# A convolution with the sequences as weights in column tiles and the Toeplitz matrices streaming

**Trace summary.** One profiled execution on the slowest core, in us unless ns is written; L12 is line 12 of the kernel. 1 busy time (PEld: TensorE's weight loads), 2 busy tenths in 40 slices (PEclk: granted clock), 3 DMA queues, 4 the chain that ended last, 5 costly groups with the idle time before them and its releaser, 6 DMA issues. The chain is left out here.

```text
span 2838.7 us, 37986 instructions
## 1 busy us (share of the span) xinstructions
PE 2449.6 (86%) x10966; PEld 1411.7 (50%) x10966; DVE 1540.6 (54%) x3871; ACT 1035.8 (36%) x2115; POOL 1224.5 (43%) x1144
## 2 busy tenths in 40 slices
PE   4998799999999978886989996999999966666685
PEld 3887444444444445554447875444444433334533
DVE  5897322222222279995348885232222269994375
ACT  2555222222222246652235552222222246663061
POOL 4870244444444465551450001444444456663331
PEclk9999699999999989996999996999999987776595
DMA  7000000000000030000310000111111100002201
GB/s 188 1 2 0 22 25 26 26 26 26 26 23 26 15 95 1 0 0 2 89 30 1 0 0 3 44 34 33 30 33 33 30 1 1 0 0 60 59 0 30
DMA packets 67331, 73.88 MB, mean 26 GB/s; under 512 B 13809, under 2 KB 40187, under 8 KB 67227
## 3 DMA queue, kind: packets, MB, share of 16 engines
q1 hardware_dynamic: 59012, 64.89, 8.2%
q10 hardware_dynamic: 8191, 7.91, 1.1%
q0 software_dynamic: 48, 0.13, 0.0%
HBM read 70.29 MB, written 2.62 MB: 26 GB/s over the span
## 5 line engine op out<-in xcount | busy, mean ns | idle before, releaser
L1463 POOL TENSOR_TENSOR big_b<-big_b 128x512 f32<-128x512 f32 x288 | 363.6, 1267 | 463.8 <-PE psum L1365 334.1
L1441 DVE TENSOR_TENSOR big_b<-big_b,psum 128x512 f32<-128x512 f32 x296 | 203.5, 688 | 555.7 <-PE psum L1381 531.8
L1415 ACT ACTIVATE big_b<-psum 128x512 f32<-128x512 f32 x296 | 176.8, 597 | 572.4 <-PE psum L1379 571.8
L1463 POOL TENSOR_TENSOR big_a<-big_a 128x512 f32<-128x512 f32 x192 | 242.6, 1267 | 310.3 <-PE psum L1365 237.7
L1441 DVE TENSOR_TENSOR big_a<-big_a,psum 128x512 f32<-128x512 f32 x200 | 137.5, 687 | 374.8 <-PE psum L1381 362.7
L1365 PE MATMUL psum<-big_b,big_a 128*128 128x512 f32 x512 | 262.6, 595 | 3.7 <-POOL big_b L1463 3.7
L1379 PE MATMUL psum<-xnT,big_a 128*128 (+1 forms) x512 | 262.4, 594 | 1.0 <-DVE big_b L1335 1.0
L1381 PE MATMUL psum<-xnT,big_a 128*128 (+1 forms) x512 | 262.4, 594 | 0.0
L1415 ACT ACTIVATE big_a<-psum 128x512 f32<-128x512 f32 x200 | 119.4, 597 | 387.6 <-PE psum L1379 386.9
L525 POOL TENSOR_TENSOR all_rstd<-all_spread,minus_half 128x4 f32<-128x4 f32 x64 | 65.7, 1074 | 382.6 <-DVE all_spread L487 382.6
L1365 PE MATMUL psum<-big_a,big_b 128*128 128x512 f32 x400 | 205.3, 595 | 3.8 <-POOL big_a L1463 3.5
(11 more groups left out here) (343 smaller groups left out, 4664.0 us busy)
## 6 DMA issues: line engine op xcount, KB each, us to landing
big_b<-expert_weights SPq DMA_DIRECT2D x64, 256.0 KB, 3.1
big_a<-expert_weights SPq DMA_DIRECT2D x64, 256.0 KB, 3.2
big_b<-expert_weights SPq DMA_DIRECT2D x64, 128.0 KB, 3.1
big_a<-kernel_pad SPq DMA_DIRECT2D x8, 1024.0 KB, 9.9
big_a<-in_L_ffn_w_gate_dram ACTq DMA_DIRECT2D x1, 2048.0 KB, 10.2
big_a<-in_L_ffn_w_up_dram ACTq DMA_DIRECT2D x1, 2048.0 KB, 15.3
out_dram<-x SPq DMA_DIRECT2D x8, 256.0 KB, 2.3
big_a<-in_L_ffn_down_w_dram SPq DMA_DIRECT2D x1, 1536.0 KB, 6.9
```

What stands on the lines that cost most here:

```text
L1415: act.activation(acted[c % 2], gate_bank[c % 2][:, :], ACT.Silu).then_inc(silu_ok.sem, 1)
L1441: dve.tensor_tensor(product[c % 2], acted[c % 2], up_bank[c % 2][:, :], ALU.mult).then_inc(prod_ok.sem, 1)
L1463: ins = pool.tensor_tensor(hidden[c % 3], product[c % 2], weight[k % RING], ALU.mult)
```

**Starting point.**

- median of 3 runs: 2841.48 us (2839.08 to 2844.82)
- profiled execution: 2840.43 us, span 2838.7 us
- mean granted clock of TensorE: 0.908
- PE busy, share of the span: 2449.6 us (86%)
- DVE busy: 1540.6 us (54%)
- matmuls of the convolution (L1947): 256 instructions, 51.8 us busy

**Computes.**

```python
# 32 sequences of 128 tokens with 128 channels; K has one filter of 128 taps for each channel
K = 2.0 * jnp.einsum('dn,dnl->dl', dC, powers).real
n = 2 * L
Kf = jnp.fft.rfft(K, n=n, axis=-1)
xf = jnp.fft.rfft(x, n=n, axis=1)
y = jnp.fft.irfft(xf * Kf.T[None], n=n, axis=1)[:, :L]
return y + x * D_skip
```

**Patch.** The roles of the operands are swapped. The 32 columns of a channel in x_rev become the stationary operand, and the Toeplitz matrix streams with its 128 columns. The output of a channel has 32 partitions (the sequences) and 128 elements (the positions), and four channels in turn are put to the partitions 0, 32, 64 and 96, that is to four column tiles of the array. So the output is turned the other way: ScalarE copies the bank to SBUF, TensorE transposes it in four blocks of 128x128, one step behind the matmuls, and VectorE copies the result to y as before. The loops are written out, and with them the waits become those of single steps: a load of a Toeplitz buffer waits for the step that read that buffer, and a flip for the copy two groups before it.

```diff
@@ -1903,63 +1903,75 @@
 
 
 
+
             n_steps, RING = P // CH, 4
             toeplitz = [big_a[:, i * CH * P:(i + 1) * CH * P].rearrange("p (c t) -> p c t", c=CH) for i in range(RING)]
             t_in = [sig(f"toeplitz{u}") for u in range(RING)]
-            conv_made, y_ok = sig("convolved"), sig("y_copied")
+            conv_made, conv_kept, y_turned3, y_ok = (sig(k) for k in ("convolved", "convolved_kept", "conv_turned", "y_copied"))
             x_flipped, x_rev_ok = sig("x_in_flipped"), sig("x_reversed")
             x_rev = xnT[:].rearrange("p (b d) -> p b d", b=B)
+            kept = [big_b[:, u * GT:(u + 1) * GT] for u in range(2)]
+            conv_bank, turn_bank = banks[0:2], banks[4:6]
             with nc.Block() as block:
                 @block.sync
                 def _(sp):
                     sp.wait_ge(*kernel_stored(16))
-                    with sp.Fori(0, n_steps // RING) as i:
-                        for u in range(RING):
-
-                            sp.wait_ge(*conv_made(RING * i))
-                            src = bass.AP(kernel_dram.tensor, (RING * i + u) * (CH * 2 * P), [[1, P], [2 * P, CH], [1, P]])
-                            sp.dma_start(toeplitz[u], src).then_inc(t_in[u].sem, 16)
+                    for step in range(n_steps):
+                        if step >= RING:
+                            sp.wait_ge(*conv_made(step - RING + 1))
+                        src = bass.AP(kernel_dram.tensor, step * (CH * 2 * P), [[1, P], [2 * P, CH], [1, P]])
+                        sp.dma_start(toeplitz[step % RING], src).then_inc(t_in[step % RING].sem, 16)
 
                 @block.scalar
                 def _(act):
-                    with act.Fori(0, NG // 2) as i:
-                        for u in range(2):
-                            g = 2 * i + u
-                            act.wait_ge(*x_flipped(g + 1))
-                            act.copy(xnT[:, bass.ds(g * GT, GT)], banks[2 + u][:, :]).then_inc(x_rev_ok.sem, 1)
+                    for g in range(NG):
+                        act.wait_ge(*x_flipped(g + 1))
+                        act.copy(xnT[:, g * GT:(g + 1) * GT], banks[2 + g % 2][:, :]).then_inc(x_rev_ok.sem, 1)
+                    for step in range(n_steps):
+                        act.wait_ge(*conv_made(step + 1))
+                        if step >= 2:
+                            act.wait_ge(*y_turned3(step - 1))
+                        act.copy(kept[step % 2], conv_bank[step % 2][:, :]).then_inc(conv_kept.sem, 1)
 
                 @block.tensor
                 def _(pe):
-                    with pe.Fori(0, NG // 2) as i:
-                        for u in range(2):
-                            g = 2 * i + u
-                            pe.wait_ge(*x_rev_ok(2 * i))
-                            pe.matmul(banks[2 + u][:, :], flip[:], x_in[:, bass.ds(g * G, G), :].rearrange("p b d -> p (b d)"),
-                                      start=True, stop=True).then_inc(x_flipped.sem, 1)
+                    def turn(step):
+                        pe.wait_ge(*conv_kept(step + 1))
+                        if step >= 2:
+                            pe.wait_ge(*y_ok(step - 1))
+                        for k in range(4):
+                            ins = pe.transpose(turn_bank[step % 2][:, k * P:(k + 1) * P], kept[step % 2][:, k * P:(k + 1) * P], ident[:])
+                        ins.then_inc(y_turned3.sem, 1)
+
+                    for g in range(NG):
+                        if g >= 2:
+                            pe.wait_ge(*x_rev_ok(g - 1))
+                        pe.matmul(banks[2 + g % 2][:, :], flip[:], x_in[:, g * G:(g + 1) * G, :].rearrange("p b d -> p (b d)"),
+                                  start=True, stop=True).then_inc(x_flipped.sem, 1)
                     pe.wait_ge(*x_rev_ok(NG))
-                    with pe.Fori(0, n_steps // RING) as i:
-                        for u in range(RING):
-                            step = RING * i + u
-                            pe.wait_ge(*t_in[u](16 * i + 16))
-
-                            pe.wait_ge(*y_ok(RING * i + max(u - 1, 0)))
-                            for c in range(CH):
-                                ins = pe.matmul(banks[u % 2][:, c * B:(c + 1) * B], toeplitz[u][:, c, :],
-                                                x_rev[:, :, bass.ds(step * CH + c, 1)].rearrange("p b a -> p (b a)"), start=True, stop=True)
-                            ins.then_inc(conv_made.sem, 1)
+                    for step in range(n_steps):
+                        pe.wait_ge(*t_in[step % RING](16 * (step // RING) + 16))
+                        if step >= 2:
+                            pe.wait_ge(*conv_kept(step - 1))
+                        for c in range(CH):
+                            k, q = divmod(c, 4)
+                            ins = pe.matmul(conv_bank[step % 2][32 * q:32 * q + 32, k * P:(k + 1) * P], x_rev[:, :, step * CH + c],
+                                            toeplitz[step % RING][:, c, :], start=True, stop=True)
+                        ins.then_inc(conv_made.sem, 1)
+                        if step:
+                            turn(step - 1)
+                    turn(n_steps - 1)
 
                 @block.vector
                 def _(dve):
-                    with dve.Fori(0, n_steps // RING) as i:
-                        for u in range(RING):
-                            step = RING * i + u
-                            dve.wait_ge(*conv_made(step + 1))
-                            dve.tensor_copy(y[:, :, bass.ds(step * CH, CH)].rearrange("p b c -> p c b"),
-                                            banks[u % 2][:, :].rearrange("p (c b) -> p c b", c=CH)).then_inc(y_ok.sem, 1)
+                    for step in range(n_steps):
+                        dve.wait_ge(*y_turned3(step + 1))
+                        dve.tensor_copy(y[:, :, step * CH:(step + 1) * CH].rearrange("p b c -> p c b"),
+                                        turn_bank[step % 2][:, :].rearrange("p (c b) -> p c b", c=CH)).then_inc(y_ok.sem, 1)
             for s in t_in:
                 s.close(16 * (n_steps // RING))
-            conv_made.close(n_steps)
-            y_ok.close(n_steps)
+            for s in (conv_made, conv_kept, y_turned3, y_ok):
+                s.close(n_steps)
             x_flipped.close(NG)
             x_rev_ok.close(NG)
```

**Predicted.** It took the Toeplitz loads to bound the changed convolution: about 30 us from 2599, plus a 4.5 us tail, ends the stage near 2634, 36 us less, 2805 us. Allowing for a low clock, it predicted 2808 us, range 2801 to 2823.

**Outcome.** Run time went down by 1.2%.

The changed kernel takes 2806.12 us, the median of 4 runs (2804.11 to 2813.6), against 2841.59 us before, the median of 4 runs as well. The ratio is 0.9883, with a 95% interval of 0.9866 to 0.99. The profiled executions differ by 2840.43 - 2806.0 = 34.4 us.

The account below looks back on a forecast made before the run.

Parts of the forecast that it names:

- TensorE bounds the stage, at the lower clock, with a wait of 6.3 us for a late load: Convolution before the change: TensorE at 1.2 GHz takes 24.3 and 27.5 us for its halves, waiting 6.3 us between them.
- Column tiles overlap; 32 instructions take at most 1.7 us: Convolution matmuls: a 16-channel step's 32 instructions, at about 0.053 us each as in an attention stage, take at most 1.7 us.
- A step of some 2.5 us, up to 4.5 at half the clock: Convolution step of 16 channels: matmuls, 0.5 us of transposes and switches take about 2.5 us, up to about 4.5 at half clock.
- The loads bound the stage, 3.8 us each, and the last lands near 2630: Toeplitz loads: 1 MB each at 265 GB/s in about 3.8 us, eight in about 30 us from 2599.
- A tail of 4.5 us: Behind the last load: one step, ScalarE's copy, the transposes and the DVE copy of 1.01 us, together some 4.5 us.
- 36 us less, 2805 us, and 2808 us to allow for a low clock: Stage ends near 2634 instead of 2669.9; with a low clock near 2649, 21 us less; value taken nearer the first.
- The way to a slower kernel: no overlap and a low clock: Convolution steps take 6.8 us plus 1 us, 63 us from 2610.6; kernel about 2848 us; chance of slower 0.04.

**Why the prediction was right.**

The main cause of the outcome: in this stage TensorE took 6.8 us for 16 channels, because it loaded 128x128 weights in every instruction at the lower level of its clock (0.21 us an instruction there, 0.11 at the upper one); the new form takes 1.3 us for the matmuls of 16 channels and 0.7 us for the transposes at the upper level, 2.0 and 1.1 us at the lower one, so that the loads from DRAM, 3.5 us for 16 channels, now set the pace. The stage shrank from 72.8 to 36.4 us. With the new waits alone, and the old matmuls, it took 62.4 us.

- *TensorE bounds the stage, at the lower clock, with a wait of 6.3 us for a late load.* Right. With the old matmuls and only the waits of single steps the stage became 10.4 us shorter: the 6.3 us, and 3.6 us of the flips, which ended that much earlier after the first load's issue. The other 26.0 us are the operands' swap.
- *Column tiles overlap; 32 instructions take at most 1.7 us.* Right, and better than two tiles in an attention stage let expect: 32 take 1.23 to 1.27 us at the full clock, since four tiles overlap, not two. (The 0.053 us an instruction read there is the spacing once the first is done; its 16 instructions in 1.07 us are 0.067 us each by plain division, which was the working used for the transposes beside them.) With all outputs forced in one tile, 32 took 3.71 us, and the kernel 2818.19 us.
- *A step of some 2.5 us, up to 4.5 at half the clock.* Measured 1.8 us where nothing waited for loads (in the kernel with half of them left out), and 3.0 us at the lower level. The matmuls were over-estimated, the four transposes under-estimated (0.5 us forecast, 0.66 measured at the full clock). Both steps are under the load's time, so the error of the terms did not reach the sum; this is why the clock, which did fall for about 10 us, did not matter.
- *The loads bound the stage, 3.8 us each, and the last lands near 2630.* Right: the last step starts at 2631.07 us with a wait for its load, in a stage that began 1.4 us later. Two small errors cancelled in the 3.8 us, which is luck: a load is 1024 KB, 1.05 MB, and at the 265 GB/s read ahead it would take 4.0 us; but they moved at 288 to 298 GB/s, 3.5 to 3.6 us each. Without the last four loads the kernel took 2798.38 us, and its stage was 4.8 us shorter than with them.
- *A tail of 4.5 us.* Measured 3.7 us, from the start of the last step at 2631.07 us to the end of the last copy at 2634.81 (2632.92 + 1.89); the next stage begins at 2635.13.
- *36 us less, 2805 us, and 2808 us to allow for a low clock.* Measured 36.4 us in the stage, 2806.12 us in all. The addition for the clock was not needed.
- *The way to a slower kernel: no overlap and a low clock.* It did not come: the tiles overlapped, and the clock fell for about 10 us only. With all outputs forced in one tile, which takes the overlap away, the clock stayed at 1.00, and the kernel was still 0.8% faster than before.

What the prediction did not see is why the old form was slow. It took the low clock as given and priced the swap against it. With the old weights kept, waits of single steps, and 64 instead of 32 columns streamed, half of them for nothing, the clock stayed at its upper level and the kernel took 2809.48 us; the stage, 39.8 us, is 3.4 us from the one with swapped operands. Of the 26.0 us that the swap brought over the waits, 22.6 were to be had by keeping the clock up. The other 3.4 us are what the faster steps add before the loads from DRAM bound the stage.

The Trainium skill, page TensorEngine Tiling (Array Packing), section Performance Considerations, advises this very exchange: where the streamed dimension is 32, swap stationary and streaming operand and tile the columns four times. Its section Tiling Modes says that tiles load and multiply in parallel. The trace agrees: 0.031 us an instruction in four tiles against 0.111 in one.

**What to carry to other kernels.**

Where a matmul streams few columns behind a full load of weights, read the granted clock of that stretch beside the busy time: the stretch may be paying for a low clock, and swapping the operands with column tiles, or even streaming more columns over the same weights, can halve it. Then ask how much of the faster engine the next bound lets through. Here half of the tiles' overlap could be lost at no measurable cost, because loads of 3.5 us a step hid it, while losing all of it cost 8.7 us of the stage. Issue loads into a ring when the buffer they need is free and not once a round: the wait that this removed was 6.3 us of the stage. Loops written out, with waits of single steps between the flips and their copies, brought another 3.6 us.

**What was not expected of the hardware.**

**The clock fell while the engine was recorded as 100% busy.** With 32 columns streamed behind each 128x128 load, the granted clock was 1.00 for the first 3 us, 0.64 from 2612 to 2616 us and 0.50 from there on, with 4.00 us of 4.00 and then 44.00 of 44.00 busy and no gap. With 64 columns in the same program it was 1.00 throughout the matmuls. Why the number of columns makes this difference no run shows. The Trainium skill, TensorE: Matmul & The Clock Gate, Part 1, puts the clock down to how busy the engine has been; the trace shows that the busy time of the profile is no measure of that.

**Streaming 128 columns that lie 512 bytes apart took 0.22 us an instruction, where 128 neighbouring ones take 0.11.** The kernel with the old operands and 128 columns streamed, those of four channels, had 20 loads of weights in 4.38 us at the clock of 1.00. The row below, from the timeline of the changed kernel's first attention stage, is of matmuls with weights of the same size and 128 columns next to one another: (1.06 - 0.27) / 7 = 0.113 us each.

```profile
105.74 1.06 PE L679 MATMUL psum<-wo,big_b 128*128 128x128 f32 x8
```

With 64 columns 512 bytes apart an instruction took 0.112 us, no more than with 32 at the full clock. That fits a stream at half the rate hidden behind the load of the weights: 128 neighbouring columns took 0.111 us in one column tile, so 64 distant ones would take 0.11 us and 128 of them 0.22, an estimate. No run changed the distance alone, and in the same runs an instruction also wrote over outputs of the one before, so it stays an inference. The Trainium skill, SBUF — State Buffer, section Door 1: The DMA port swizzle, says that SBUF is read in lines of 16 bytes and that each access that crosses to a new line pays a penalty; the numbers above fit it, but do not show it to be the cause.
